# Residual rows added in the linear stage instead of in attention, with a new plan of weight loads

## What was changed

Attention evicts the weighted rows alone: ScalarE copies them from PSUM, scaled by the reciprocal of the row sum, into one of two buffers `ost`, and they are stored. The residual rows are loaded in the linear stage beside the stored ones (`xin`), added on VectorE (`ysum`), and the first layer norm's square, variance and power follow there tile by tile. The weights get six chunk buffers in the summing phase and four later (five and three before); the last six chunks of W1 and the last four of W2 are made ternary from the buffer in which they were summed, so 118 chunk loads remain of 128. The weight phases start later (`W_PHASES`), row transposes are issued later (`T_UPTO`), the weight loads stand ahead of the row loads in the queue, and the linear stage has six row buffers in place of eight. The first row transpose of the linear stage stands behind the whole of attention's.

```diff
-NY = 8
+NY = 6
...
-W_STEPS = [("sum", n) for n in range(32)]
-for _n in range(32):
-    W_STEPS += [("quant", _n), ("sum", 32 + _n)]
-W_STEPS += [("quant", 32 + _n) for _n in range(32)]
-W_PHASES = [(2, 12, 0, 32), (14, 20, 32, 96), (22, 26, 96, 128)]
-W_SLOT = [n % 5 if n < 32 else n % 3 for n in range(NL)]
...
+def weight_plan():
+    loads, steps = [], []
+    count = {"sum": 0, "quant": 0}
+    def load(chunk, slot):
+        loads.append(Chunk(chunk, slot))
+        return loads[-1]
+    def step(kind, c):
+        c.readers.append((kind, count[kind], len(steps)))
+        steps.append((kind, count[kind], c))
+        count[kind] += 1
+    rows = []
+    for n in range(32):
+        rows.append(load(n, n % 6))
+        step("sum", rows[-1])
+    stay = {c.slot: c for c in rows[26:]}
+    todo = list(range(26))
+    for slot in (4, 5):
+        step("quant", stay[slot])
+    sums = list(range(32, 64))
+    k = 0
+    for slot in range(4):
+        step("quant", stay[slot])
+        step("sum", load(sums.pop(0), slot))
+    while todo:
+        step("quant", load(todo.pop(0), k % 4))
+        k += 1
+        if len(sums) > 4:
+            step("sum", load(sums.pop(0), k % 4))
+            k += 1
+    rows = []
+    while sums:
+        rows.append(load(sums.pop(0), k % 4))
+        step("sum", rows[-1])
+        k += 1
+    for c in rows:
+        step("quant", c)
+    for n in range(32, 60):
+        step("quant", load(n, k % 4))
+        k += 1
+    return loads, steps
...
+W_MIXED = 32 + 64
+W_PHASES = [(4, 13, 0, 32), (15, 20, 32, W_MIXED), (22, 26, W_MIXED, 128)]
+SCALE_AT = (15, 22)
...
-T_UPTO = [6, 8, 9, 10, 11, 12, 14, 16, 18, 20, 21] + [min(22 + o, NT) for o in range(22)]
+T_UPTO = [4, 4, 6, 8, 9, 10, 12, 12, 15, 18, 20, 20, 21, 22, 24, 24, 25, 26, 28, 28, 29, 30] + [NT] * 11
...
-        def eres(sl):
+        def ost(sl):
             return med[:, 25600 + 2048 * sl:25600 + 2048 * (sl + 1)].bitcast(F32)
         def wslot(sl):
-            if sl < 3:
-                return med[:, 31744 + 2048 * sl:31744 + 2048 * (sl + 1)].bitcast(F32)
-
-            return big[:, 28672 + 2048 * (sl - 3):28672 + 2048 * (sl - 2)].bitcast(F32)
+            if sl < 4:
+                return med[:, 29696 + 2048 * sl:29696 + 2048 * (sl + 1)].bitcast(F32)
+            return big[:, 28672 + 2048 * (sl - 4):28672 + 2048 * (sl - 3)].bitcast(F32)
...
         def y1t(sl):
-            if sl < 3:
+            if sl < 2:
                 return wslot(sl)
-            if sl < 6:
-                return eres(sl - 3)
-            return med[:, 19456 + 2048 * (sl - 6):19456 + 2048 * (sl - 5)].bitcast(F32)
+            if sl < 5:
+                return med[:, 19456 + 2048 * (sl - 2):19456 + 2048 * (sl - 1)].bitcast(F32)
+            return ost(0)
+        def xin(sl):
+            return wslot(2 + sl) if sl < 2 else ost(1)
...
-                    qi, j = ORDER[o - 1], (o - 1) % 3
+                    qi, j = ORDER[o - 1], (o - 1) % 2
                     q.wait_ge(s_avfree, o)
-                    q.dma_start(y1pre_h[128 * qi:128 * (qi + 1), :], eres(j)).then_inc(s_y1st[j], 16)
-                if o == NT - 1:
-                    xq_transp(0)
-
-
+                    q.dma_start(y1pre_h[128 * qi:128 * (qi + 1), :], ost(j)).then_inc(s_ost[j], 16)
+            xq_transp(0)
             for i in range(NT):
...
-                        q.wait_ge(s_wabs, 32)
+                        w_stores(2)
                     q.dma_start(etm(k), enc[128 * k:128 * (k + 1), :]).then_inc(s_encld[k % 8], 16)
                     seen["enc"] += 1
...
             def y1_load(k):
-                q.wait_ge(s_y1st[k % 3], 16 * (k // 3 + 1))
-                q.dma_start(y1t(k % NY), y1pre_h[128 * ORDER[k]:128 * (ORDER[k] + 1), :]).then_inc(
-                    s_y1ld[k % NY], 16)
+                q.wait_ge(s_ost[k % 2], 16 * (k // 2 + 1))
+                rows_of = slice(128 * ORDER[k], 128 * (ORDER[k] + 1))
+                q.dma_start(y1t(k % NY), y1pre_h[rows_of, :]).then_inc(s_y1ld[k % NY], 16)
+                q.dma_start(xin(k % 3), enc[rows_of, :]).then_inc(s_xin[k % 3], 16)
+            def rstd_first(k):
+                q.wait_ge(s_epiA, k + 1)
+                q.tensor_tensor(rstdA[:, k % 4:k % 4 + 1], uA[:, k % 2:k % 2 + 1], nhalf,
+                                ALU.pow).then_inc(s_rstdA, 1)
...
-            for o in range(3):
-                eres_load(o)
             for o in range(NT + 1):
-                enc_loads(T_UPTO[o] + 5)
                 if o >= 1:
                     w_loads(o)
+                enc_loads(T_UPTO[o] + 5 if o < 11 else T_UPTO[o] + 3)
                 if o == LASTG - 1:
                     w_stores(64)
-                if 2 <= o < NT - 1:
-
-                    q.wait_ge(s_sqA, o - 1)
-                    q.wait_ge(s_y1st[(o + 1) % 3], 16 * ((o - 2) // 3 + 1))
-                    eres_load(o + 1)
...
+                    for k in range(2):
                         y1_load(k)
+                if o == NT - 1:
                     q.wait_ge(s_nhalf, 1)
...
+                    rstd_first(0)
...
+            for j in range(2):
+                q.wait_ge(s_ost[j], 16 * (NT // 2))
+            q.wait_ge(*av_done[NT - 1])
+            for k in range(2, 4):
+                if k == 3:
+                    q.wait_ge(s_ysum, 1)
+                y1_load(k)
+            rstd_first(1)
...
             for i in range(NT + 2):
...
+                if i + 2 < NT:
+                    rstd_first(i + 2)
...
+                k = i + 4
+                if k < NT:
+                    q.wait_ge(s_ysum, k - 2)
                     if k >= NY:
                         q.wait_ge(s_outst[k % NY], 16 * (k // NY))
                     y1_load(k)
...
+            def square_first(k):
+                q.wait_ge(s_ysum, k + 1)
...
+                q.activation(junk[:, :], y1t(k % NY), AF.Square, scale=1.0 / 32.0, accum_out=msq,
+                             saturate=False).then_inc(s_sqA, 1)
...
-                    w_sums(w_due(o - 1), w_due(o))
                 if o >= 1:
-                    q.wait_ge(s_avfree, o)
-                    if o >= 2:
-                        q.wait_ge(s_epiA, o - 1)
-                        q.wait_ge(s_sqA, o - 1)
-                    q.activation(junk[:, :], eres((o - 1) % 3), AF.Square, scale=1.0 / 32.0,
-                                 accum_out=msq, saturate=False).then_inc(s_sqA, 1)
+                    j = (o - 1) % 2
+                    q.wait_ge(*av_done[o - 1])
+                    q.wait_ge(s_rcp, o)
+                    if o >= 3:
+                        q.wait_ge(s_ost[j], 16 * ((o - 1) // 2))
+                    q.activation(ost(j), pav[:, :], AF.Copy, scale=rcp[:, j:j + 1]).then_inc(s_avfree, 1)
+                w_sums(w_due(o - 1), w_due(o))
...
+                if o == NT - 1:
+                    square_first(0)
...
+                    if sup == 3 and i + 2 < NT:
+                        square_first(i + 2)
...
+                    if s == 0 and o >= 1:
+                        reciprocal_sum(o - 1)
...
+            def reciprocal_sum(o):
                 v.wait_ge(*exp_done[o])
+                v.wait_ge(own.sem, own.n)
+                v.reduce_sum(t2, sums[o % 2][:, 0:nsup_of(o)], axis=AXX).then_inc(own.up(), 1)
+                v.wait_ge(own.sem, own.n)
+                if o >= 2:
+                    v.wait_ge(s_avfree, o - 1)
+                v.reciprocal(rcp[:, o % 2:o % 2 + 1], t2).then_inc(s_rcp, 1)
...
+            def ysum(k):
+                y = y1t(k % NY)
+                v.wait_ge(s_y1ld[k % NY], 16 * (k // NY + 1))
+                v.wait_ge(s_xin[k % 3], 16 * (k // 3 + 1))
+                v.wait_ge(own.sem, own.n)
+                v.scalar_tensor_tensor(y, y, 1.0, xin(k % 3), ALU.mult, ALU.add,
+                                       accum_out=rows[:, k % 2:k % 2 + 1]).then_inc(s_ysum, 1)
+                v.wait_ge(s_ysum, k + 1)
+                v.tensor_scalar(nmA[:, k % 4:k % 4 + 1], rows[:, k % 2:k % 2 + 1], -1.0 / 1024.0, None,
+                                ALU.mult).then_inc(own.up(), 1)
+            def variance(k):
+                nm = nmA[:, k % 4:k % 4 + 1]
+                v.wait_ge(s_sqA, k + 1)
+                v.wait_ge(own.sem, own.n)
+                v.scalar_tensor_tensor(tA, nm, nm, msq, ALU.mult, ALU.subtract).then_inc(own.up(), 1)
+                v.wait_ge(own.sem, own.n)
+                v.tensor_scalar(uA[:, k % 2:k % 2 + 1], tA, -1.0, EPS, ALU.mult, ALU.add).then_inc(s_epiA, 1)
...
                 if o == NT:
-                    att_epi_b(NT - 2)
-                if o >= 1:
-                    att_epi_a(o - 1)
+                    reciprocal_sum(NT - 1)
                 if o == NT - 2:
                     v.wait_ge(s_ps, ps.index["E", NG - 1, 7] + 1)
                     bias_split()
+                    ysum(0)
+                if o == NT - 1:
+                    variance(0)
+                    ysum(1)
```

(180 more changed lines are left out.)

9 lines of the change are left out of this document (1 added, 8 removed).

## What the kernel has to compute

```python
encR = einsum('bnd,de->bne', encoding, R)             # encoding (8, 4096, 1024)
scores = einsum('bnd,bmd->bnm', encR, encoding)       # causal
A = softmax(scores + mask, axis=2)
x = layernorm(encoding + einsum('bnm,bmd->bnd', A, encoding))

def bitlinear(x, W, b):
    w_scale = clip(mean(abs(W)), EPS, None)
    Wq = clip(round(W / w_scale), -1, 1) * w_scale
    x_scale = clip(max(abs(x), axis=-1), EPS, None)
    xq = clip(round(x * (127 / x_scale)), -128, 127) * (x_scale / 127)
    return einsum('bnd,hd->bnh', xq, Wq) + b

h = gelu(bitlinear(x, W1, b1))                        # W1 (4096, 1024)
out = layernorm(x + bitlinear(h, W2, b2))             # W2 (1024, 4096)
```

## The kernel as it stood

| what | value |
|---|---|
| median of 3 runs | 1746.49 us (1744.21 to 1748.86) |
| the profiled execution, its own time | 1744.26 us |
| its span on the profiled core (core 3) | 1742.5 us |
| spans of the 8 cores | 1712.6 to 1742.5 us |
| TensorE matmul busy | 1533.2 us, 88% of the span |
| VectorE busy | 879.1 us, 50% |
| ScalarE busy | 422.8 us, 24% |
| GpSimd busy | 219.0 us, 13% |
| moved by DMA | 236.73 MB, mean 136 GB/s |

### Its profile

The page is one execution under the profiler, slowest core; times in us unless marked ns, Lnnn a source line. Parts: engine busy times, 40 slices in busy tenths (PEclk is TensorE's granted clock), DMA queues, the critical chain, the costliest instruction groups (busy, mean ns, idle before and its releaser), DMA issues.

```text
span 1742.5 us, 22698 instructions; the slowest of 8 cores (1712.6 to 1742.5 us)
## 1 busy us (share of the span) xinstructions
PE 1533.2 (88%) x7172; PEld 676.7 (39%) x7172; DVE 879.1 (50%) x2013; ACT 422.8 (24%) x810; POOL 219.0 (13%) x368
## 2 busy tenths in 40 slices
PE   5466698775759999987999999999999999999995
PEld 1123243332324444433444444444444444444442
DVE  2233235434446686244646565656556565656552
ACT  2242333222222132122222222121212121213120
POOL 2111101222221231012000000000000000000000
PEclk8688799887979999998999999999999999999998
DMA  9999999888878698367334343424252524253321
GB/s 239 196 216 206 183 208 203 209 206 204 200 187 213 153 257 166 88 206 206 72 73 97 72 100 69 110 60 112 57 112 58 111 63 106 63 106 67 78 56 49
DMA packets 328838, 236.73 MB, mean 136 GB/s; under 512 B 285520, under 2 KB 285520, under 8 KB 328720
## 3 DMA queue, kind: packets, MB, share of 16 engines
q1 hardware_dynamic: 285104, 89.77, 30.1%
q0 software_dynamic: 41312, 139.22, 29.1%
q10 hardware_dynamic: 2304, 6.29, 1.1%
HBM read 132.97 MB, written 41.94 MB: 100 GB/s over the span
## 4 chain that ended last, share of the span: by engine, by line
PE 69%; DMA 13%; SPq 5%; DVE 4%; issue 4%; ACT 2%; POOL 1%; DVEq 0%; ACTq 0%; POOLq 0%
PE pav L1029 25%; PE bank L1014 25%; PE pav L971 7%; PE bank L950 6%; DMA med<-w1t 5%; PE bank L936 3%; SPq L406 3%; DMA med<-med 3%; DMA med<-w2t 3%; SPq L429 2%; ACT med L602 1%; DMA ones_sb<-ones_i 1%; DMA big<-big 1%; PE bank L1006 1%; DVE med L652 1%
## 5 line engine op out<-in xcount | busy, mean ns | idle before, releaser
L1014 PE MATMUL bank<-big,med 128*128 128x512 fp8e4 x2048 | 455.4, 381 | 0.0
L1029 PE MATMUL pav<-big,med 128*128 128x512 fp8e4 x2048 | 447.2, 379 | 1.7 <-DVE med L818 1.7
L629 ACT ACTIVATE big<-bank,stats 128x512 f32<-128x512 f32 x256 | 176.0, 688 | 690.3 <-PE bank L1014 690.0
L971 PE MATMUL pav<-big,med 128*128 128x512 bf16 x1056 | 254.8, 403 | 94.1 <-DMA med<-med 54.5
L1029 PEld LDWEIGHTS pav<-big,med 128*128 128x128 bf16 x2048 | 200.4, 98 | 243.3 <-issue 1.9
L1014 PEld LDWEIGHTS bank<-big,med 128*128 128x128 bf16 x2048 | 195.6, 98 | 249.0 <-issue 23.7
L950 PE MATMUL bank<-big,med 128*128 128x512 bf16 (+3 forms) x1152 | 240.2, 366 | 29.9 <-DVE med L683 28.4
L772 DVE TENSOR_REDUCE stats<-big 128x1 f32<-128x512 f32 x256 | 169.7, 682 | 100.6 <-ACT big L629 99.8
L971 PEld LDWEIGHTS pav<-big,med 128*128 128x128 bf16 x1056 | 107.3, 103 | 232.8 <-issue 124.7
L950 PEld LDWEIGHTS bank<-big,med 128*128 128x128 bf16 x1152 | 111.4, 100 | 152.4 <-issue 36.5
L818 DVE SCALAR_TENSOR_TENSOR med<-pav,stats,med 128x1024 f32<-128x1024 f32 x32 | 41.1, 1284 | 233.4 <-PE pav L1032 233.4
(11 more groups left out here) (90 smaller groups left out, 876.3 us busy)
## 6 DMA issues: line engine op xcount, KB each, us to landing
med<-w2t POOLq DMA_DIRECT2D x64, 512.0 KB, 5.8
med<-w1t POOLq DMA_DIRECT2D x52, 512.0 KB, 8.8
med<-enc POOLq DMA_DIRECT2D x32, 512.0 KB, 7.9
y1pre_h<-med SPq DMA_DIRECT2D x32, 512.0 KB, 6.2
med<-y1pre_h POOLq DMA_DIRECT2D x32, 512.0 KB, 4.8
out<-med POOLq DMA_DIRECT2D x32, 512.0 KB, 3.0
big<-enc POOLq DMA_DIRECT2D x32, 256.0 KB, 13.1
big<-w1t POOLq DMA_DIRECT2D x12, 512.0 KB, 13.4
```

The lines of the kernel that those rows point to most:

```text
L629: q.activation(hbig[:, 512 * sup:512 * (sup + 1)], bank[pf.slot[i, sup]][:, :], AF.Gelu, scale=s1c[:, i % 2:i % 2 + 1]).then_inc(s_g, 1)
L971: mm = t.matmul(pav[:, 512 * hf:512 * (hf + 1)], AT_sb(sl)[:, 128 * (bb % 4):128 * (bb % 4 + 1)], etm(bb)[:, 512 * hf:512 * (hf + 1)], sta ...
L1014: mm = t.matmul(bank[pf.slot[i, sup]][:, :], xf[:, 128 * d:128 * (d + 1)], w1tb(d)[:, 512 * sup:512 * (sup + 1)], start=False, stop=(d == 7))
L1029: t.matmul(pav[:, 512 * hf:512 * (hf + 1)], hf_[:, 128 * c:128 * (c + 1)], w2tb(c)[:, 512 * hf:512 * (hf + 1)], start=(c == 0), stop=False)
```

## Measured

Run time went up by 0.9%.

The changed kernel took 1759.07 us (median of 9 runs, 1751.91 to 1768.37), the kernel before 1744.71 us beside it: 1.009 of its time, interval 1.0061 to 1.0119. It is slower by about 15 us, where 38 us less were forecast. Its profiled execution took 1763.58 us, with a span of 1762.0 us on the profiled core, core 7.

The account below looks back on a forecast made before the run. It took DMA (95% busy from 200 to 400 us) and weight loads to bound attention's mixed phase, and TensorE the linear stage. 1746 - 48 (freed loads) + 10 (handover) = 1708 us, range 1672 to 1742.

Parts of the forecast that it names:

- moving loads out of attention shortens it: Attention: taking out 32 residual loads (16.8 MB) and ten weight loads (5.2 MB) shortens it, by some 48 us.
- about half of 86 us of freed DMA time, put at 48 us: Stretch before 524.18 us: 22 MB less is about 86 us of engine time; about half, some 48 us, shortens it.
- later row transposes cost nothing in the sum: Attention: row transposes behind those of A got no time in the 1708 us sum, only a place in the slower case.
- the strongest way to a slower kernel: Row transposes behind A's and evictions queued on ScalarE stall attention as much as loads free: about 1756 us; slower 0.11.
- the handover loses 10 us: Attention to linear stage: first row transpose later, some 5 us; second tile's rows behind third tile's sum, some 5 us.
- the added sum per tile costs nothing in the steady linear stage: Steady linear stage: VectorE, 179.94 busy of 300 us, has room for a 1.3 us sum more per tile; nothing added.

Follow-up runs that it names:

- the kernel with both edits: Changed kernel with the old row-transpose list put back and the linear stage's first row transpose issued a tile earlier, against the kernel before: 0.9897 (0.9766 to 1.0028).

## Looking back

### Why the prediction was wrong

The prediction was 1708 us, the measurement 1759.07, 1.009 of the kernel before. The main cause of the slowdown is the later list of row transposes (`T_UPTO`), which SyncE issues in one queue with the transposes of A, the attention weights. With the old list put back alone, and everything else of the change kept, the kernel took 0.9912 of the time before; with the first row transpose of the linear stage early as well, attention ended at 757 us in place of 778 (781 before the change).

- **That moving loads out of attention shortens it: right.** Leaving 29 of the 32 residual loads, and GpSimd's waits ahead of them, out of the kernel before brought the last eviction 24 us earlier and the time to 0.9902.
- **That about half of 86 us of freed DMA time, put at 48 us (half is 43), is on the path: mis-sized by two.** The changed kernel with the old list and the early first transpose ended attention 24 us earlier than before. The share was a guess from the busy DMA engines. It took the mixed phase (the tiles up to 20, where W1 is made ternary while W2 is summed) as the place of the gain, since weight loads end its chain. But there TensorE took 254.0 us before, from the end of tile 13 to that of tile 20, 250.5 without the residual loads, and 253.3 with the change, its fourth buffer and the old list. The gain came ahead of it and behind it, some 12 us each.
- **That later row transposes cost nothing in the sum: the step that failed.** They were named, with evictions queued on ScalarE, as the strongest way to a slower kernel, at about 1756 us, and put into the sum with no time. The 1756 came close, but half by luck: moving the weight sums on ScalarE back ahead of the eviction hardly changed the time (from 1.009 to 1.0056 of that before, with overlapping intervals), and in the costliest place it was A's transposes that stood behind the rows', not the rows' behind A's. The new list has three row transposes behind tile 8 and three behind tile 9, where the old one had two. They hold SyncE's queue, and A's transposes of the next tile go out behind them: in tile 9 23.0 us after the first exponential (14.3 with the old list and the early first transpose), in tile 10 22.5 us (2.2). From the eviction of tile 8 to that of tile 10 the changed kernel took 59 us, the kernel with both edits 38; this is the whole of the 21 us that the later list cost at the last eviction, nearly all that the freed loads had given. TensorE's own wait for row transposes rose too, from 2.7 to 24.7 us, but 13 us of these lay between tiles 13 and 20, where the old list gained only 1 to 2 us. The diff told enough to see the three and three. The list also sets when the rows are loaded, and the runs do not tell the two apart.
- **That the handover loses 10 us: the mechanism right, the size low.** It lost 14 us (54.8 for 40.8 from the last eviction to the first W2 matmul). The first transpose took 21.59 us to land in the chain, where 5 had been put in. Issued a tile earlier it gave 8 us back, at 1.0035 of the time before; the other 6 are the second tile's rows behind the third tile's sum, as predicted, though that sum's loads waited for the last tile's store to land (8.85 us) and not for the W2 loads ahead of them.
- **That the added sum per tile costs nothing in the steady linear stage: right.** From the first W2 matmul to the end it took 908.8 us in place of 907.5.

One theory formed afterwards fell too: that the time was lost where GpSimd sat 32.7 us before a weight load, since ScalarE did its sums behind the eviction. With the sums put first again that wait fell to 17.6 us, and the mixed phase stayed at 258.1 us for 257.1 by its evictions: TensorE waited for the eviction instead.

### What to carry to other kernels

A change that frees a resource and moves a schedule is two changes; price each by itself, and give the named risk a time in the sum, since here the move took back all that the freed loads gave. Loads that are on the chain do not show that traffic bounds a stretch: leave some of them out and see. When a change moves an eviction to another engine, do not mark stages by the eviction: here it made a stretch look 14 to 16 us longer that TensorE went through in the same time. Where two kinds of transfer share an issuing queue, look at what stands behind the later kind, not only at who waits for it.

### What the runs showed of the hardware that had not been expected

A row transpose, 1.2 us of SyncE's queue at its shortest, held it for up to 11.26 us on the profiled core of the changed kernel and 12.95 us on that of the kernel with the old list and the early first transpose. What sets this issue time no run here shows. ScalarE evicted a 128x1024 tile from PSUM in 1112 ns, scaled, where VectorE with the residual and the row sum took 1284.
